# A third PSUM bank for the shifted scores of a softmax attention, shared in rotation with the transposed maxima

**Trace summary.** The page is one execution under the profiler, slowest core; times in us unless marked ns, Lnnn a source line. Parts: engine busy times, 40 slices in busy tenths (PEclk is TensorE's granted clock), DMA queues, the critical chain, the costliest instruction groups (busy, mean ns, idle before and its releaser), DMA issues. The chain is left out here.

```text
span 847.4 us, 13521 instructions; the slowest of 8 cores (843.8 to 847.4 us)
## 1 busy us (share of the span) xinstructions
PE 798.8 (94%) x5338; PEld 565.5 (67%) x5338; DVE 505.1 (60%) x955; ACT 358.1 (42%) x606; POOL 166.2 (20%) x249
## 2 busy tenths in 40 slices
PE   3999999999999999999999797899999999999897
PEld 2788878788879788888788683122222222389797
DVE  5643564554564554564544557867888887375455
ACT  2731144611263412273322221266777777642121
POOL 2452020003020000010300101047888001100001
PEclk9999999999999999999999999599999999999999
DMA  7410000002010000010000011233343110200000
GB/s 186 134 51 26 1 24 27 1 2 9 2 63 19 1 1 2 13 44 1 30 1 2 1 45 54 74 118 99 118 143 92 34 34 22 53 1 1 1 1 25
DMA packets 20733, 32.98 MB, mean 39 GB/s; under 512 B 7633, under 2 KB 13993, under 8 KB 20417
## 3 DMA queue, kind: packets, MB, share of 16 engines
q1 hardware_dynamic: 14399, 15.31, 6.5%
q0 software_dynamic: 4832, 16.46, 6.4%
q10 hardware_dynamic: 1440, 0.36, 0.4%
HBM read 27.43 MB, written 4.57 MB: 38 GB/s over the span
## 5 line engine op out<-in xcount | busy, mean ns | idle before, releaser
L1436 DVE TENSOR_REDUCE tops<-raw 128x1 f32<-128x1024 f32 x128 | 151.8, 1218 | 34.9 <-PE raw L1543 34.8
L1520 ACT ACTIVATE pt<-shifted 128x512 f32<-128x512 f32 x242 | 132.7, 598 | 45.0 <-PE shifted L1573 44.0
L1543 PE MATMUL raw<-ks,qs 96*128 96x512 bf16 x256 | 94.6, 413 | 10.5 <-PEq L115 4.2
L1573 PE MATMUL shifted<-qs,ks 96*128 96x512 bf16 x242 | 93.6, 393 | 1.0 <-ACT pt L1520 0.5
L1573 PEld LDWEIGHTS shifted<-qs,ks 96*128 96x128 bf16 x242 | 23.0, 98 | 95.6 <-ACT pt L1520 72.0
L958 PE MATMUL num_den<-vt,work 128*128 128x65 f32 x512 | 71.1, 262 | 0.0
L1584 PE MATMUL av<-pt,v_all 128*9 128x512 f32 x512 | 67.8, 602 | 0.1
L958 PEld LDWEIGHTS num_den<-vt,work 128*128 128x128 f32 x512 | 67.3, 192 | 0.0
L848 PE MATMUL upd<-wo,work 128*128 128x256 f32 x256 | 58.0, 379 | 0.8 <-ACT work L771 0.8
L955 PE MATMUL num_den<-state,qT 128*128 128x130 f32 x256 | 55.4, 298 | 1.1 <-ACT work L790 1.1
L490 DVE TENSOR_TENSOR work<-kq,causal 128x512 f32<-128x512 f32 x64 | 41.1, 683 | 21.8 <-PE kq L919 21.8
(11 more groups left out here) (243 smaller groups left out, 1385.1 us busy)
## 6 DMA issues: line engine op xcount, KB each, us to landing
w_in<-in_L_ffn_w POOLq DMA_DIRECT2D x16, 512.0 KB, 5.0
ks<-k_parts SPq DMA_DIRECT2D x12, 288.0 KB
x<-in_x POOLq DMA_DIRECT2D x4, 512.0 KB, 4.6
x<-in_L_attn_Wf POOLq DMA_DIRECT2D x4, 512.0 KB, 4.2
x_norm<-in_x POOLq DMA_DIRECT2D x3, 512.0 KB, 5.3
k_parts<-parts SPq DMA_DIRECT2D x12, 128.0 KB, 2.4
qs<-q_parts SPq DMA_DIRECT2D x15, 72.0 KB
kT<-in_L_attn_Wk SPq DMA_DIRECT2D x1, 1024.0 KB, 9.8
```

Of the source, the lines that this page charges most:

```text
L1436: v.tensor_reduce(tops[:, g % 2, tile, half:half + 1], S1[u % 2][:, :], axis=AX.X, op=ALU.max)\
L1520: s.activation(pt[:, r % (2 * PARTIALS), :], score_bank(r), ACT.Exp, scale=KPH ** -0.5).then_inc(exp_done, 1)
L1543: last = pe.matmul(S1[unit % 2][:, part * 512:(part + 1) * 512], qs[0:ROWS, h % KEY_SETS, tile * P:(tile + 1) * P], ks[0:ROWS, h % KEY_SET ...
L1573: pe.matmul(score_bank(r), ks[0:ROWS, h % KEY_SETS, c * P:(c + 1) * P], qs[0:ROWS, h % KEY_SETS, :], start=True, stop=True).then_inc(shift ...
```

**Timings so far.**

| what | value |
| --- | --- |
| median of 3 runs | 848.17 us (848.08 to 850.9) |
| the profiled execution | 849.38 us, span 847.4 us on its slowest core |
| busy share over the span: PE, DVE, ACT, POOL | 94%, 60%, 42%, 20% |
| attention: first raw product to the last product of its closing part | 525.9 to 741 us |
| in the attention, 640 to 680 us: PE, DVE, ACT busy | 40.0, 33.0, 31.1 us of 40 |
| granted clock from 560 to 780 us | 1.00 |
| distance between starts of back-to-back raw and shifted products, middle of the attention | 0.22 us |

**Computes.**

```python
x = _layernorm(x + linear_attention_and_mlp(x))          # stage 1, not touched
# stage 2, of which the change touches the softmax attention: H = 16, KPH = 8
Q = (hs @ q_w + q_b).reshape(B, S, H, HD).transpose(0, 2, 1, 3)
K = (hs @ k_w + k_b).reshape(B, S, H, KPH).transpose(0, 2, 1, 3)
V = (hs @ v_w + v_b).reshape(B, S, H, KPH).transpose(0, 2, 1, 3)
scores = jnp.einsum('bhsk,bhtk->bhst', Q[..., :KPH], K) / math.sqrt(KPH)
attn = jax.nn.softmax(scores, axis=-1)
ao = jnp.einsum('bhst,bhtv->bhsv', attn, V)
# then the output projection, router, 8 experts, final layer norm (stage 3, not touched)
```

**Patch.** The bank that transposed maxima and denominators shared becomes a third bank of shifted scores. Shifted products and transpositions are numbered together in TensorE's order (score_slot, turn_slot), and number n goes to bank n % 3; each waits for the reader of number n - 3, which is an exponential or VectorE's copy of maxima. The bank switch for the tail (TAIL) is gone: three banks serve to the end. The denominators are spread into the second half of the raw bank S1[1], after all raw banks have been read. The raw products contract 72 rows in place of 96.

```diff
-TAIL = H * KEY_TILES - LEAD - GROWTH + PARTIALS
+def turned_ahead_of(r):
+    quad, i = divmod(r, PARTIALS)
+    grows = quad % 2 and quad // 2 < GROWTH
+    k = quad * PARTIALS + LEAD + min(quad // 2, GROWTH) + (0, 1, 3, 5 if grows else 4)[i]
+    return sum(TG * RAWS * (g + 1) + 2 * after(g) - 1 < k for g in range(GROUPS))
+def score_slot(r):
+    return r + turned_ahead_of(r)
+def turn_slot(g):
+    return g + sum(turned_ahead_of(r) <= g for r in range(H * KEY_TILES))
...
-        S2 = [ps(f"shifted{i}", [P, 512]) for i in range(2)]
+        S2 = [ps(f"shifted{i}", [P, 512]) for i in range(3)]
         AV = ps("av", [P, 512])
-        SPREAD = ps("spread_den", [P, 512])[0:EARLY, :]
-        TR = SPREAD[0:PARTS * TG * NT, 0:P // 2].bitcast(BF16)
+        SPREAD = S1[1][0:EARLY, 512:1024]
+        def turned_tops(g):
+            return S2[turn_slot(g) % 3][0:PARTS * TG * NT, 0:P // 2].bitcast(BF16)
...
         def score_bank(r):
-            if r < TAIL:
-                return S2[r % 2][:, :]
-            return (S2[0][:, :], S2[1][:, :], S1[1][:, 0:512], S1[1][:, 512:1024])[r % 4]
+            return S2[score_slot(r) % 3][:, :]
...
-                v.tensor_copy(top_rows[:, g % 2, :], TR[:, :]).then_inc(rows_ready, 1)
+                v.tensor_copy(top_rows[:, g % 2, :], turned_tops(g)).then_inc(rows_ready, 1)
...
-                last = pe.matmul(S1[unit % 2][:, part * 512:(part + 1) * 512], qs[0:ROWS, h % KEY_SETS, tile * P:(tile + 1) * P],
-                                 ks[0:ROWS, h % KEY_SETS, quarter * 512:(quarter + 1) * 512], start=True, stop=True)
+                last = pe.matmul(S1[unit % 2][:, part * 512:(part + 1) * 512], qs[0:STACK, h % KEY_SETS, tile * P:(tile + 1) * P],
+                                 ks[0:STACK, h % KEY_SETS, quarter * 512:(quarter + 1) * 512], start=True, stop=True)
...
+            def wait_for_slot(n):
+                for g in range(GROUPS):
+                    if turn_slot(g) == n - 3:
+                        pe.wait_ge(rows_ready, g + 1)
+                for r in range(H * KEY_TILES):
+                    if score_slot(r) == n - 3:
+                        pe.wait_ge(exp_done, r + 1)
             def turn_tops(g):
                 pe.wait_ge(tops_ready, g + 1)
-                if g:
-                    pe.wait_ge(rows_ready, g)
-                else:
+                if g == 0:
                     pe.wait_ge(b_made, 2)
-                pe.transpose(TR[:, :], ...).then_inc(tops_turned, 1)
+                wait_for_slot(turn_slot(g))
+                pe.transpose(turned_tops(g), ...).then_inc(tops_turned, 1)
...
             def shifted(r):
-                if r >= TAIL + 4:
-                    pe.wait_ge(exp_done, r - 3)
-                elif r >= TAIL + 2:
-                    pe.wait_ge(raw_taken, H * UNITS)
-                elif r >= 2:
-                    pe.wait_ge(exp_done, r - 1)
+                wait_for_slot(score_slot(r))
                 pe.matmul(score_bank(r), ks[0:ROWS, ...], qs[0:ROWS, ...], start=True, stop=True).then_inc(shifted_full, 1)
...
-            pe.wait_ge(rows_ready, GROUPS)
+            pe.wait_ge(raw_taken, H * UNITS)
             pe.matmul(SPREAD, heads[:, :], den[:, 0, :], start=True, stop=True).then_inc(den_spread, 1)
```

More of the change, by code:

```diff
@@ L1542, in raw @@
                     pe.wait_ge(raw_taken, unit - 1)
-                last = pe.matmul(S1[unit % 2][:, part * 512:(part + 1) * 512], qs[0:ROWS, h % KEY_SETS, tile * P:(tile + 1) * P],
-                                 ks[0:ROWS, h % KEY_SETS, quarter * 512:(quarter + 1) * 512], start=True, stop=True)
+                last = pe.matmul(S1[unit % 2][:, part * 512:(part + 1) * 512], qs[0:STACK, h % KEY_SETS, tile * P:(tile + 1) * P],
+                                 ks[0:STACK, h % KEY_SETS, quarter * 512:(quarter + 1) * 512], start=True, stop=True)
                 if part:
                     last.then_inc(raw_full, 1)
+            def wait_for_slot(n):
[5 more added lines that the diff above has]
+                        pe.wait_ge(exp_done, r + 1)
             def turn_tops(g):
                 pe.wait_ge(tops_ready, g + 1)
-                if g:
-                    pe.wait_ge(rows_ready, g)
-                else:
+                if g == 0:
                     pe.wait_ge(b_made, 2)
-                pe.transpose(TR[:, :], top_parts[:, :, :].rearrange("p i c -> p (i c)"), identb[:, :]).then_inc(tops_turned, 1)
+                wait_for_slot(turn_slot(g))
+                pe.transpose(turned_tops(g), top_parts[:, :, :].rearrange("p i c -> p (i c)"), identb[:, :]).then_inc(tops_turned, 1)
             def raw_and_turn(k):
```

**After the run.** New time over old: 1.0064, so slower.

The changed kernel took 856.27 us (median of 12 executions) against 850.8 us for the kernel before, timed beside it: ratio 1.0064, 95% interval 1.0043 to 1.0086, slower by 5.5 us. Ratios, mean spans of cores and counts of cores in this document leave out the executions in which one die ran long at a lower clock (2 of 14 with the change). The profiled execution took 853.67 us; its cores span 844.3 to 851.9 us, those of before 843.8 to 847.4. Over all timed executions the fastest of the eight cores took 2.3 us more than before in the mean, the mean core 3.0 us more (848.5 against 845.5), and the slowest 5.3 us more (853.5 against 848.3): all cores moved, and the slow ones moved most.

A forecast was written before the change was run, and what follows sets the result against it. The prediction took TensorE's order to set the attention's pace, with the tail on TensorE's path to the experts. It summed 848.2 - 1.9 (third bank) + 2.6 (tail) = 848.9 us, range 844.5 to 852.

The forecast's parts named there:

- 72 rows cost what 96 do: Raw products in the attention: contracting 72 rows takes as long as 96, since 512 columns stream either way; no time change.
- a cost of switching between row counts: Rival for a slower result: alternating products of 72 and 96 rows costs time; no size given, a small chance.
- The tail loses 2.6 us: Quads without raw products: three banks make the fourth shifted product wait for an exponential, about 0.4 us a quad, 2.6 lost.
- the quad with the last transposition: In the tail: this quad loses about 0.6 us, against 0.4 for each of six others.
- The third bank gains 1.9 us: Attention quads: no wait for an exponential two products back; 33 plain quads gain 1.6 us, the first twelve perhaps 0.3.
- a quad with a transposition: In the attention: gains nothing, because the transposition takes a turn in the rotation and leaves two effective banks.
- the start: First twelve quads of the attention, which also wait for VectorE: the third bank gains perhaps 0.3 us.
- The new wait for the copy of the maxima is free: After a transposition: the copy ended at 651.65, before the first product needing its bank started at 652.30; no cost.
- spreading the denominators elsewhere moves nothing: Denominators spread into a raw bank: no time moved, because the raw banks are long read by then.

**Why the prediction was wrong.**

The forecast was 848.9 us, 0.7 us more than before, from 1.9 us gained by the third bank and 2.6 us lost in the tail. Measured were 856.3 us against 850.8 for the kernel before, 5.5 us more.

**The main cause.** (A quad is TensorE's unit of work here: four shifted products, the raw products between them, one weighing. The tail is the last quads, which have no raw products; the closing part follows it.) Two parts of the change each cost about half a per cent, and the third gave about half a per cent back. The raw products of 72 rows, taken to be free, cost 3.0 to 3.4 us in the mean span of the cores; the tail on three banks cost 2.9 to 3.6 us in that mean and 4.2 to 5.4 us on the slowest core, which sets the time. With the third bank alone (raw products of 96 rows, the tail on four banks as before) the kernel ran at 0.9953 of the kernel before. With 72-row raw products added it ran at 1.0011, and with the three-bank tail added to that at 1.0064: +0.58% and +0.53%. In the mean span of the cores: 845.5 us before, 841.9 with the bank alone, 845.2 with 72 rows, 848.5 with the three-bank tail. In another order the parts cost much the same: with the bank and the three-bank tail but 96 rows the ratio was 1.0016 and the mean core 845.5, and with the three-bank tail alone 1.0069 and 848.4.

**72 rows cost what 96 do: the step that failed.** A single product did cost the same: in the middle of the attention a median of 379 ns with 72 rows and with 96. The Trainium skill says likewise of small contractions, in TensorE: Matmul & The Clock Gate, "Why this matters for your kernels": one product with fewer rows takes as long as one with all of them; by that the trace agrees. But the attention starts at half clock, and with 72 rows it stayed there for longer. In three kernels with the third bank and 72 rows the half clock lasted 27.3 to 34.1 us on each of the 24 profiled cores; in three with 96 rows (one of them in its first four heads alone) it lasted 20.5 to 23.9 us on each of 24. The changed kernel and the same with 96 rows differ in nothing but the rows, and ran the same products in the same order; the first twelve quads took 45.0 us with 72 rows and 42.9 with 96, in the mean of the profiled cores, and over the whole span of all timed executions the granted clock is 0.9795 and 0.9837. Giving 96 rows back to the first four heads alone recovered it: 42.7 us for these quads against 45.0, and 1.0023 in place of 1.0064 overall. Another 0.6 us is spread over the plain quads (34.64 against 34.48 us per twelve). I had named a cost of switching between row counts as the way to be slower and gave it a small chance; the cost was real, but most of it came by the clock. Whether the 0.6 us are such a switching cost isn't shown. The same page of the Trainium skill, "What's actually happening", has the clock gated by default and released by recent activity; the return of the clock during the first dense quads agrees with it.

**The tail loses 2.6 us: right in its waits, incomplete in its price.** Two stretches, quads 56 to 62 and then quad 63 up to the experts' first product, show 2.24 + 0.42 = 2.66 us, because the fourth shifted product of a quad waits 0.26 us for an exponential and quads take 2.38 us in place of 1.94. That the sum came out so well is partly luck: the quad with the last transposition lost 0.86 us where 0.6 was forecast, and of the six that were to lose 0.4 each, one lost 0.10. What was missed is what the slowest core loses beyond these waits, and the clock in the closing part. Where it fell to half, the last stretch took 13.3 to 14.8 us in place of 10.4, and the slowest of eight cores sets the time. In the timed executions the slowest core lay 5.0 us above the mean core with the change and 2.7 us before. Three banks in the tail of the kernel before, and nothing else, gave 5.3 us and a ratio of 1.0069. Filling the tail's gaps on TensorE with products that nobody reads left the quads as long and brought 3.4 us and 1.0030. In each of three pairs of kernels that differ in the tail the three banks widened this distance (2.7 to 5.3, 3.1 to 4.3, 4.1 to 5.0 us), so the tail's cost on the slowest core is measured. That its gaps do this by making falls of the clock more likely is not shown: with the gaps filled, TensorE busy for 12.98 of 13 us in the tail, three of eight profiled cores still fell; with the tail put back on four banks, two did; with the change as it is, two; and the granted clock over all timed executions is nearly the same in the three (0.9796, 0.9791, 0.9795). What tips the clock on one core and not on another running the same program stays open.

**The third bank gains 1.9 us: too small.** Alone it gained 4.0 us. The mechanism was right: quads 12 to 56 gave 1.9 us on an undisturbed core (128.3 to 126.4), where 1.6 were forecast; a plain quad went from 2.86 to 2.81 us, and a quad with a transposition stayed at 3.07, as forecast. (The steps between products were put at 0.22 us and their seven at 1.51; seven times 0.22 is 1.54. With the bank alone the fourth shifted product of a quad starts 1.52 us after the first, 1.57 before, so the 0.05 us of waiting hold.) What was mis-sized is the start: the half clock lasted 20.5 us on seven cores and 23.9 on one, against 27.3 on six of eight before, so that the first twelve quads took 43.2 us in place of 44.4, a gain of 1.2 us where I had put down 0.3. Another 0.5 us came from quads 56 to 63 (15.28 to 14.79), counted in the forecast as 0.4 within the tail.

**The new wait for the copy of the maxima is free, and spreading the denominators elsewhere moves nothing: the trace bears both out.** The copy ended at 647.91 us, the load for the product that needed its bank began at 648.56, 0.86 us after the load before it had ended, as in a quad without a copy. The spread product stands directly behind the last weighing, as before.

At the start the two missed effects, of the bank and of the rows, nearly cancel in the changed kernel: the first twelve quads took 44.4 us in the mean of the profiled cores before and 45.0 after. What shows in its total is the tail, by its waits and by what the slowest cores lose beyond them, while the 4 us that the bank could have brought are gone.

**What to carry to other kernels.**

Where a dense stretch of TensorE starts at half clock, or ends in a sparse one, sum the path in microseconds and then ask what the change does to the clock at both edges. An edit that leaves every product as long as it was at full clock can still move the clock. On several cores, look at the spread of the spans, not only at the mean core: a fall on one core in eight costs the whole kernel. A change in three parts whose sum is near zero should be timed part by part; here the third bank alone, with raw products of 96 rows and the four-bank tail kept, made the kernel 0.47% faster.

**What the runs showed of the hardware that was not expected.**

- The number of contracted rows bears on the clock of TensorE. With a third bank and raw products of 96 rows, 24 of them zeros on the queries' side in the first four heads, the half clock at the start of the attention lasted 20.5 to 23.9 us on all 24 profiled cores of three kernels; with 72 rows, 27.3 to 34.1 us on all 24 of three others. Whether the count of the rows does it or what stands in them wasn't separated.
- At full clock a quad whose raw products contract 72 rows between shifted products of 96 took 0.013 us longer, (34.64 - 34.48) / 12. Whether it is the alternation that costs this wasn't isolated.
- A fall of the clock in the closing part came on some cores and not on others of the same execution, and cost 3 to 4.4 us of the last stretch. It came on three of eight cores even where TensorE had been busy for nearly all of the tail before it.
